# Expert choice and slot lists as one stage with the second attention's keys and values, and gathers with a place for every tile

**Profile.** How to read it: one execution, slowest core, us unless ns; L and a number is a source line. 1 busy time by engine, 2 the same in 40 slices (tenths; PEclk the granted TensorE clock), 3 DMA queues, 4 the chain that set the end, 5 groups by cost and what they waited for, 6 DMA issues and landing times. The chain is left out here.

```text
span 1403.5 us, 26250 instructions
## 1 busy us (share of the span) xinstructions
PE 1075.3 (77%) x8905; PEld 780.0 (56%) x8905; DVE 878.5 (63%) x2038; ACT 774.0 (55%) x1518; POOL 818.4 (58%) x1190
## 2 busy tenths in 40 slices
PE   5682588997449998535699878879997884999995
PEld 5431476664438887324466644647775552655563
DVE  6789869997541211434599968969996685333331
ACT  3378567887635454324588867648887541232221
POOL 5200437887335552846177759838887454688775
PEclk9796799999669999767799989999999996999998
DMA  3000010110138886212001111000110311455542
GB/s 117 9 0 0 3 17 15 20 21 12 50 103 241 242 227 177 55 38 48 6 15 21 21 24 16 1 3 17 21 20 17 150 38 42 93 103 101 105 92 22
DMA packets 98101, 81.63 MB, mean 58 GB/s; under 512 B 54585, under 2 KB 77122, under 8 KB 97714
## 3 DMA queue, kind: packets, MB, share of 16 engines
q1 hardware_dynamic: 82386, 62.19, 15.9%
q0 software_dynamic: 15584, 17.78, 7.5%
HBM read 56.69 MB, written 15.66 MB: 52 GB/s over the span
## 5 line engine op out<-in xcount | busy, mean ns | idle before, releaser
L1743 PE MATMUL ps<-topk_up_sb,topk_wu 128*128 128x512 f32 x256 | 121.0, 608 | 6.9 <-DVE topk_rank_a L1853 5.7
L1538 POOL DMA_INDIRECT out<-topk_shared,l3f_route_slots x64 | 100.9, 1576 | 20.0 <-issue 15.5
L1893 DVE TENSOR_TENSOR sb_xnT<-topk_ga,ps 128x512 f32<-128x512 f32 x64 | 44.0, 687 | 93.8 <-ACT topk_ga L1627 85.6
L1627 ACT ACTIVATE topk_ga<-ps 128x512 f32<-128x512 f32 x64 | 38.5, 602 | 115.5 <-PE ps L1743 79.9
L2252 ACT ACTIVATE l1f_g_h<-ps,l1f_g_wd 128x256 f32<-128x256 f32 (+1 forms) x156 | 61.5, 455 | 71.9 <-DMA l1f_g_wd<-l1f_W 37.9
L2283 DVE TENSOR_TENSOR l1f_g_y<-ps,l1f_g_wd 128x256 f32<-128x256 f32 (+1 forms) x39 | 15.6, 401 | 132.6 <-PE ps L2225 109.8
L2216 PE MATMUL ps<-l1f_g_xgT,l1f_g_wu 128*128 128x256 f32 (+1 forms) x312 | 70.7, 370 | 9.4 <-ACT l1f_g_xgT L2244 6.7
L2160 POOL DMA_INDIRECT l1f_g_xg<-l1f_rows,l1f_route_slots x71 | 67.9, 956 | 15.6 <-issue 10.5
L554 POOL TENSOR_TENSOR l2x_half<-l2x_prob 128x608 f32<-128x608 f32 x32 | 40.8, 1276 | 60.8 <-ACT l2x_prob L673 60.8
L1534 POOL DMA_INDIRECT topk_xg<-l3f_rows,l3f_route_slots x64 | 63.9, 998 | 19.7 <-issue 18.0
L1743 PEld LDWEIGHTS ps<-topk_up_sb,topk_wu 128*128 128x128 f32 x256 | 45.5, 193 | 50.7 <-issue 42.9
(11 more groups left out here) (526 smaller groups left out, 3396.0 us busy)
## 6 DMA issues: line engine op xcount, KB each, us to landing
l1f_g_wd<-l1f_W SPq DMA_DIRECT2D x39, 322.0 KB
l1f_g_wu<-l1f_W SPq DMA_DIRECT2D x39, 256.0 KB
topk_wu<-l3f_W SPq DMA_DIRECT2D x16, 512.0 KB
l1f_y_rows<-l1f_g_y SPq DMA_DIRECT2D x32, 128.0 KB
topk_wd<-l3f_W SPq DMA_DIRECT2D x16, 256.0 KB
l3f_rows<-l3f_route_own_rows SPq DMA_DIRECT2D x1, 2304.0 KB
sb_x<-x SPq DMA_DIRECT2D x8, 256.0 KB, 7.2
sb_l0f_up<-sb_l0f_up SPq DMA_DIRECT2D x128, 9.6 KB
```

The source lines that it names most:

```text
L1538: pool.indirect_dma_start(out=out_rows, out_offset=spot(g, i), in_=y[g % 2][:, i, :], in_offset=None, compute_op=ALU.add).then_inc(y_added ...
L1743: ins = pe.matmul(ps[:, 2 * (c % 2) + i, :], wu[g % W][:, (i * CX + c) * P:(i * CX + c + 1) * P], xgT[g % 2][:], start=True, stop=True)
```

**Starting point.**

| what | value |
|---|---|
| time, median of 3 runs | 1372.54 us (1369.9 to 1374.32) |
| span of the profiled execution | 1403.5 us |
| mean granted TensorE clock | 0.904 |
| 368.0 to 378.6 us, `top_two` | busy PE 0.00, DVE 7.57, ACT 1.51, POOL 0.58; clock 0.52 |
| 378.6 to 404.6 us, `slot_lists` | busy PE 8.32, DVE 20.82, ACT 11.97, POOL 1.88; clock 0.61 |
| 404.6 to 559.0 us, `chosen_experts` | busy PE 137.90, DVE 22.02, ACT 73.08, POOL 75.55; clock 0.97 |
| 559.0 to 693.0 us, `combine_project` | busy PE 66.44, DVE 54.04, ACT 49.55, POOL 68.00; clock 0.76 |

**Reference program.**

```python
def _L1_ffn_ref(x, Wp, sim_matrix, temperature, W1, b1, W2, b2):
    pn, sn = _l2norm(x @ Wp.T), _l2norm(sim_matrix)          # 8 experts
    gate_scores = pn @ sn.T / temperature
    top_v, top_i = jax.lax.top_k(gate_scores, 2)
    gate_probs = softmax(top_v)
    comb = sum(one_hot(top_i, E) * gate_probs[..., None], axis=-2)
    h = gelu(einsum('bsd,edf->ebsf', x, W1) + b1)
    eo = einsum('ebsf,efd->ebsd', h, W2) + b2
    return einsum('ebsd,bse->bsd', eo, comb)

def _L2_xattn_ref(x, ctx, Wq, Wkv, Wproj, q_gamma, k_gamma):   # 16 heads of 8
    q = rmsnorm(heads(x @ Wq), q_gamma)
    k, v = heads(ctx @ Wkv)
    k = rmsnorm(k, k_gamma)
    return merge(softmax(q @ k.T / sqrt(8)) @ v) @ Wproj

x = x + tanh(g_ffn[1])   * _L1_ffn_ref(_layernorm(x), ...)
x = x + tanh(g_xattn[2]) * _L2_xattn_ref(_layernorm(x), ctx_1024, ...)
```

**Modification.**

- `top_two` and `slot_lists` become one stage, `choose_slots`. TensorE counts the chosen experts as soon as VectorE has the sum of the two choices; the shares of the two experts (with their Exp) are made at the end of VectorE's program.
- In this stage TensorE and ScalarE also make layer 2's keys, their squared sums, and 6 of 8 blocks of values. The reciprocal root is a power of -0.5 on GpSimd, in place of Sqrt on ScalarE and a reciprocal on VectorE. Three of seven spreads of the root are made here.
- Two tables move from ScalarE to GpSimd; the product with the token number moves from VectorE to ScalarE.
- `chosen_experts` begins with the other four spreads and the seven products that norm the keys; its first product waits for them.
- `combine_project` keeps layer 2's last 2 blocks of values and layer 3's keys, ahead of the first block, and layer 3's values between the blocks. It has 32 gather buffers in place of 8, and GpSimd waits for no add.
- Layer 2's keys, values and weights get places that live through the three stages; some buffers share memory with tensors that are idle.

```diff
@@ choose_slots
+            def values(b):
+                sc.wait_ge(v_made, b + 1)
+                sc.activation(vall[:, b * BLK:(b + 1) * BLK], ps[0:KEYS, VALUE_BANK[b % 2], :], ACT.Copy).then_inc(v_kept, 1)
...
+            def by_token(p):
+                sc.wait_ge(hot_ready, p + 1)
+                sc.activation(hi_num[p][:, :, 0, :], hi_hot[p][:], ACT.Copy, scale=token[:]).then_inc(hi_half, 1)
...
+            sc.activation(hi_table[:], iota_hi[:].unsqueeze(1).broadcast_to([P, CH, NHI]), ACT.Copy).then_inc(table_ready, 1)
+            for c in range(4):
+                key(c)
+            sc.wait_ge(shifted, 1)
+            sc.activation(p2[:], p2[:], ACT.Exp).then_inc(exp_ready, 1)
+            for c in range(4, NK):
+                key(c)
+            sc.wait_ge(k_summed, NK)
+            sc.activation(kroot[:], ps[:, 7, 0:KB], ACT.Identity, bias=u["eps"][:]).then_inc(k_ready, 1)
+            for b in range(EARLY_VALUES):
+                values(b)
+            sc.wait_ge(iotas, 6)
+            widen(0)
+            widen(1)
+            by_token(0)
+            by_token(1)
@@ TensorE
+            for c in range(4):
+                key(c)
+                if c >= 1:
+                    key_sum(c - 1)
+            counts()
+            for c in range(4, NK + 1):
+                if c < NK:
+                    key(c)
+                key_sum(c - 1)
+            for b in range(EARLY_VALUES):
+                values(b)
             product(0)
             product(1)
+            pe.wait_ge(k_inverted, 1)
+            pe.wait_ge(v_kept, EARLY_VALUES)
+            for c in range(EARLY_SPREADS):
+                ins = pe.matmul(ps[:, 1 + c, 0:KB], u["to_features"][:, c, :], kroot[:], start=True, stop=True)
@@ GpSimd
+            pool.tensor_copy(lo_table[:], iota_lo[:].unsqueeze(2).broadcast_to([P, P, CH])).then_inc(lo_table_ready, 1)
+            pool.tensor_copy(tile_table[:], tile[:].unsqueeze(2).broadcast_to([P, CH, NHI])).then_inc(tile_table_ready, 1)
...
+            pool.tensor_tensor(kroot[:], kroot[:], power[:].broadcast_to([P, KB]), ALU.pow).then_inc(k_inverted, 1)
@@ VectorE
+            v.wait_ge(lo_table_ready, 1)
             low(0)
+            v.wait_ge(table_ready, 1)
             high(0)
+            high(1)
             low(1)
-            high(1)
@@ chosen_experts
+            for c in range(EARLY_SPREADS, NK):
+                ins = pe.matmul(ps[:, SPREAD_BANK[c], 0:KB], u["to_features"][:, c, :], u["kroot"][:], start=True, stop=True)
...
+                if g == 0:
+                    pe.wait_ge(k_normed, NK)
                 up(g)
@@ combine_project
-        yg, xn, qsq, qn = sbs("yg", [P, 2, D], R), ...
+        yg, xn, qsq, qn = sbs("yg", [P, 2, D], NT), ...
             for n in range(NT):
-                if n >= R:
-                    pool.wait_ge(added, n - R + 1)
                 pool.wait_ge(load_step, n + 1)
...
-                    pool.indirect_dma_start(out=yg[n % R][:, c, :], out_offset=None, in_=t["y_rows"],
+                    pool.indirect_dma_start(out=yg[n][:, c, :], out_offset=None, in_=t["y_rows"],
...
+            for b in range(EARLY_VALUES, NBLK):
+                values(b)
+            for c in range(NK):
+                later_key(c)
             for b in range(NBLK):
-                if b >= 1:
-                    key_spread(b - 1)
                 turn(b)
                 if b >= 1:
                     turn_query(b - 1)
-                if b + 1 < NBLK:
-                    values(b + 1)
-                if b < NK:
-                    later_key(b)
                 query(b)
                 later_values(b)
```

More of the change, by code:

```diff
@@ L39 @@
 S_BANKS = [(0, 6), (6, 6), (12, 4)]
+KEY_CHUNK = 352
+EARLY_VALUES = 6
+EARLY_SPREADS = 3
 INV_2PI = 0.15915494309189535
@@ L1208, in _ @@
                 sp.wait_ge(shared_here, 16)
+            else:
+                sp.dma_start(t["w_next"][:], d["l2x_W"]).then_inc(loads, 16)
+                sp.dma_start(t["cols"][:, 0:2], d["l2x_gamma"]).then_inc(loads, 16)
+                sp.wait_ge(loads, 32)
         moving = w[:, 128:256 + E] if norm else w[:, 256:256 + P]
@@ L1326, in _ @@
                 v.tensor_tensor(t["scores"][:, :, 0:E], raw[:], norms[:].unsqueeze(2).broadcast_to([P, NT, E]), ALU.mult)
[L1329 to L1378, removed]
@@ L1932, in _, with choose_slots @@
             weigh(E - 1)
-def slot_lists(nc, u, stage, E, NG, two_choices):
+def choose_slots(nc, u, d, stage, E, NG, gate_at, layer):
     RW = D
@@ L1949, in slot_lists @@
     NC = 2
+    NK = NT * KEYS // KEY_CHUNK
+    KB = KEY_CHUNK
     with ExitStack() as ctx:
         s = Sems(nc, ctx, stage + "slots")
[L1952 to L1956, removed]
+        steps, sel_ready, sums, iotas, lo_ready, hot_ready, hi_ready, hi_half, listed, taken = (
+            s.one("steps"), s.one("sel_ready"), s.one("sums"), s.one("iotas"), s.two("lo_ready"), s.one("hot_ready"), s.one("hi_ready"),
+            s.one("hi_half"), s.one("listed"), s.one("taken"))
+        table_ready, lo_table_ready, tile_table_ready, sized, shifted, exp_ready = (
+            s.one("table_ready"), s.one("lo_table_ready"), s.one("tile_table_ready"), s.one("sized"), s.one("shifted"), s.one("exp_ready"))
+        rank_ready, zero_ready, power_ready, stored = s.one("rank_ready"), s.one("zero_ready"), s.one("power_ready"), s.one("stored")
+        k_made, k_squared, k_kept, k_summed, k_ready, k_inverted, k_spread, v_made, v_kept = (
+            s.one("k_made"), s.one("k_squared"), s.one("k_kept"), s.one("k_summed"), s.one("k_ready"), s.one("k_inverted"),
+            s.one("k_spread"), s.one("v_made"), s.one("v_kept"))
         def sb(name, shape, dt=F32):
             return ctx.enter_context(nc.sbuf_tensor(f"{stage}_slots_{name}", shape, dt))
+        top_rank, work, best = (sb(n, [P, NT, E]) for n in ("top_rank", "work", "best"))
+        one, two = u["hots"]
+        v1, v2, found, p1, p2 = (sb(n, [P, NT]) for n in ("v1", "v2", "found", "p1", "p2"))
+        sc_ = u["scores"][:, :, 0:E]
+        over_e = lambda a: a[:].unsqueeze(2).broadcast_to([P, NT, E])
         rows, zero = u["own_rows"], sb("zero", [P, RW])
@@ L1964, in slot_lists @@
         iota_lo, iota_hi, reset, iota_g = sb("iota_lo", [P, P]), sb("iota_hi", [P, NHI]), sb("reset", [P, 2, E]), sb("iota_g", [P, NB + 1 + SINGLES])
+        power = sb("power", [P, 1])
         token, spare_row = sb("token", [P, 1]), sb("spare_row", [P, NHI])
-        lo_hot = [sb(f"lo_hot{p}", [P, P, CH], BF16) for p in range(2)]
+        idle = u["xnT"][:].bitcast(BF16)
+        lo_hot = [idle[:, p * P * CH:(p + 1) * P * CH].rearrange("p (l n) -> p l n", n=CH) for p in range(2)]
         lo_table, lo_16 = sb("lo_table", [P, P, CH], BF16), sb("lo_16", [P, NC * CH], BF16)
@@ L1978, in slot_lists @@
         eid = sb("eid", [P, NB + SINGLES])
+        ksq = [sb(f"ksq{p}", [P, KB]) for p in range(2)]
         ps = u["ps"]
+        kroot, kT, vall, wn = u["kroot"], u["kT_next"], u["vall_next"], u["w_next"]
         sel = u["sel"]
@@ L1984, in slot_lists @@
         wide = dict(channel_multiplier=0, allow_small_or_imprecise_dtypes=True)
+        tiles = lambda b: range(b * TB, (b + 1) * TB)
+        VALUE_BANK = (0, 3)
         @block.gpsimd
@@ L2003, in _ @@
             by_tile = lambda a: a.rearrange("(n p) f -> p n f", p=P)
-            sp.wait_ge(iotas, 1)
+            sp.dma_start(by_tile(u["rows"][0:NTOK, :]), rows[:]).then_inc(stored, 16)
+            sp.wait_ge(zero_ready, 1)
             sp.dma_start(by_tile(u["rows"][NTOK:NTOK + BLK, :]), zero[:].unsqueeze(1).broadcast_to([P, TB, RW])).then_inc(stored, 16)
-            sp.dma_start(by_tile(u["rows"][0:NTOK, :]), rows[:]).then_inc(stored, 16)
             sp.wait_ge(stored, 32)
@@ L2010, in _ @@
         def _(sc):
[L2011 to L2019, removed]
@@ L2020, in _, with key @@
-            sc.activation(tile_table[:], tile[:].unsqueeze(2).broadcast_to([P, CH, NHI]), ACT.Copy).then_inc(table_ready, 1)
-            for p in range(2):
+            def key(c):
+                sc.wait_ge(k_made, c + 1)
+                if c >= 2:
+                    sc.wait_ge(k_summed, c - 1)
+                sc.activation(ksq[c % 2][:], ps[:, 5 + c % 2, 0:KB], ACT.Square).then_inc(k_squared, 1)
+                sc.activation(kT[:, c * KB:(c + 1) * KB], ps[:, 5 + c % 2, 0:KB], ACT.Copy).then_inc(k_kept, 1)
@@ L2022, in _, with widen @@
+            def values(b):
+                sc.wait_ge(v_made, b + 1)
+                sc.activation(vall[:, b * BLK:(b + 1) * BLK], ps[0:KEYS, VALUE_BANK[b % 2], :], ACT.Copy).then_inc(v_kept, 1)
+            def widen(p):
                 sc.wait_ge(hi_found, 1)
                 sc.activation(hi_wide[p][:], hi[:, p * CH:(p + 1) * CH].unsqueeze(2).broadcast_to([P, CH, NHI]), ACT.Copy).then_inc(hi_spread, 1)
-            take(0, 1)
+            def by_token(p):
+                sc.wait_ge(hot_ready, p + 1)
```

(145 more changed lines are left out.)

93 lines of the change are left out of this document (36 added, 57 removed).

**After the run.** Change in run time: +3.0%.

The changed kernel takes 1412.21 us (median of 4 executions, 1408.62 to 1414.43) and the one before 1371.22 us (1367.47 to 1374.32). The ratio is 1.030 (95% interval 1.027 to 1.033): slower by 41 us. The profiled execution of the changed kernel has a span of 1406.9 us and took 1408.62 us, so this profile can be read against the times.

The account below looks back on a forecast made before the run. The prediction took the gathers' pace of 1.30 us to set the combine stage before and after. Its terms, -4 us in combine, +2 in choice and -2 in the experts, sum to -4 us: 1368 us, range 1350 to 1378 us.

Parts of the forecast that it names:

- the sum of the merged stage: Choice stage merged with layer 2's keys and values: gains and losses together make it end net 2 us later.
- the strongest way to slower: Combine stage: stall real, caused by gathers in flight now without a pause; blocks stay behind them, 1382 us; slower overall 0.22.
- the sum of the choices and the scan: Choice stage path of 3.8 us: with the barrier gone and the shares put off, some 1.5 us go.
- taking a product from VectorE: Choice stage: VectorE gives a product away, which saves 1.5 us.
- ScalarE widens the high digits later: Choice stage: ScalarE makes six value blocks first, so widening the high digits starts some 3 us later.
- the three products behind the slot list: End of the choice stage: three spreads behind the last product add 2 us before the next stage.
- a warmer clock: Start of the experts' stage: the first products, at a warmer clock, give back 2 us.
- the 36 us of idle ScalarE: Combine stage: ScalarE standing still for 22.6 and 13.3 us, taken mostly for something the timed runs don't have.
- GpSimd's pace of 1.30 us a gather: Combine stage: 81.6 us over 63 steps, untouched by the change, sets this stage before and after.
- a real share of the pause: Combine stage: 3 us saved for whatever stall is real.
- a shorter tail: Combine stage: 1 us saved in the tail by taking away the waits and moving keys out.

**Why the prediction was wrong: a new operation without a price stood on the path.**

The prediction said 1368 us (1350 to 1378), most likely faster; the change made the kernel slower, 1412 us against 1371 us.

**The main cause.** The change makes the reciprocal root of the key sums by a power of -0.5 on GpSimd, over 128x352 elements. That one instruction takes 56.8 us, from 388.5 to 445.3 us. TensorE needs it for three products that end the merged stage, and no engine enters the next stage before them. The slots were ready at 407.95 us, so TensorE stood idle for 38.8 us and the others for about 37 us, and the experts' stage began at 450.1 us. With the power alone put back to a square root on ScalarE (0.56 us) and a reciprocal on VectorE (2.34 us), the experts' stage began at 409.65 us and the kernel took 1373.6 us against 1367.8 us for the one before, ratio 1.003 (1.001 to 1.005), where the whole change has 1.030. So nearly the whole loss is the power. The rest of the change gained nothing either: it was forecast to save 4 us.

**The step that failed: the sum of the merged stage.** It counted what was removed and what was moved, and gave the new way of making the root no term. The change takes away a square root and a reciprocal and puts in a power. The first two have rows in the trace of before:

```profile
576.11 0.55 ACT L2489 ACTIVATE l2x_c_kroot<-ps,sb_eps 128x352 f32<-128x352 f32 x1
...
579.06 2.34 DVE L2565 RECIPROCAL l2x_c_kroot<-l2x_c_kroot 128x352 f32<-128x352 f32 x1
```

The power has none in that whole trace, and the sum passed over it as if it hid behind other work. It began 18 us before TensorE had done its last product for the slot list (388.47 to 406.58), and it would have hidden had it cost less than that; it cost 56.8 us. Neither the strongest way to slower, gathers that hold ScalarE back, nor the range had room for it.

**Why it is slow.** Cut into four pieces of 88 columns, the power took 14.35 to 14.70 us for each, the first beside busy engines and the last alone, and the kernel took 1412.8 us in its one execution. The cost is the operation's own and grows with the columns, 161 ns for each in the whole instruction (56.84 us over 352). GpSimd's plain arithmetic is far cheaper: the trace of before has additions of two inputs on that engine (the line gives busy us, then mean ns of one), 2.1 ns a column:

```profile
L554 POOL TENSOR_TENSOR l2x_half<-l2x_prob 128x608 f32<-128x608 f32 x32 | 40.8, 1276 | 60.8 <-ACT l2x_prob L673 60.8
```

So the power costs some 77 times as much for a column as an addition. The Trainium skill (GPSIMD Engine Reference, section 3.1) gives about 2.6 cycles for each element of a two-input operation on GpSimd; with its 1.2 GHz that would be an estimate of 0.8 us for 352 columns. The additions agree with it, and the power, at some 70 times that estimate, does not. Nor is it the exponent read as a broadcast: GpSimd's two table copies read broadcasts too, and one took 3.60 us for 4096 columns. What GpSimd does inside the power no run shows.

**The other terms of that stage.** The prediction had the merged stage end 2 us later: 1.5 us won between the sum of the choices and the scan that follows it, 1.5 us won by taking a product from VectorE, 3 us lost because ScalarE widens the high digits later, and 2 us lost for the three products behind the slot list. Measured from the end of the scores to the start of the experts' stage, the kernel before took 35.5 us (369.06 to 404.60), the changed one 79.9 us (370.22 to 450.12), the one with the old root 38.7 us (370.93 to 409.65), and with the copies moved behind the sum as well 36.8 us (370.32 to 407.10). So without the power the merge costs 3.2 us, where 2 us were forecast, in these parts:

- From the scores to the sum of the choices it takes 3.5 us longer. Two VectorE products that lay beside GpSimd's table copies took 3.50 and 2.18 us in place of 0.42 us each, which is 4.8 us on the path that no term stood for; 1.4 us came back because the shares are now made later.
- From the sum to the scan 1.8 us are left (381.55 to 383.36) of 3.8 us: a gain of 2.0 us where 1.5 us were forecast.
- From the scan to the finished slot list it takes 1.2 us longer with the old root, where the forecast had 1.5 us (3 less 1.5). In the changed kernel ScalarE began to widen the high digits 2.6 us after they were found (390.98 to 393.54).
- From the slot list to the next stage it takes 0.5 us longer and not 2 us. The three products take 1.99 us with the old root, but they run beside VectorE's last steps on the list. In the changed kernel, at a granted clock of 0.50, they take 3.89 us.

**The experts.** The prediction gave back 2 us here, because the first products would run at a warmer clock. That step failed too. The next lines give the first 4 us of this stage and the stretch from 6 to 10 us, in the kernel before with only its gather waits gone (start 405.16), with the old root (409.65) and in the changed kernel (450.12). The columns are the length; busy us and count of TensorE's products, TensorE's weight loads, VectorE, ScalarE and GpSimd; the granted clock (0.50 is the level of 1.2 GHz); the DMA share and GB/s:

```profile
405.16:409.16 4.00, 0.00 (x0) 0.00 (x0) 0.00 (x0) 1.48 (x2) 2.96 (x6) 0.68 0.48 157
411.16:415.16 4.00, 3.31 (x8) 2.46 (x9) 0.00 (x0) 1.33 (x3) 3.24 (x5) 0.50 0.94 318
...
409.65:413.65 4.00, 2.60 (x8) 1.44 (x8) 3.53 (x7) 1.48 (x2) 2.95 (x6) 1.00 0.48 158
415.65:419.65 4.00, 3.48 (x9) 2.57 (x10) 0.00 (x0) 1.33 (x3) 3.24 (x5) 0.50 0.89 303
...
450.12:454.12 4.00, 2.60 (x8) 1.44 (x8) 3.53 (x7) 1.49 (x2) 2.94 (x6) 1.00 0.50 149
456.12:460.12 4.00, 2.33 (x6) 1.69 (x7) 0.00 (x0) 0.79 (x2) 3.26 (x5) 0.53 0.94 302
```

Both changed kernels do run the first 4 us of this stage at a granted clock of 1.00. But TensorE then waits for the first gathered rows, which it turns 5.9 us into the stage with the old root and 6.2 us in the kernel before, and in the stretch that follows the granted clock is 0.50 in both; VectorE begins its first result 16.0 and 16.1 us in. The whole stage takes 154.6 us with the old root against 155.9 us and 156.9 us in two profiles with the old choice stage; that gain of 1 to 2 us is not made at the first products, and where it comes from is not shown. In the changed kernel the stage takes 157.0 us (450.12 to 607.12); its first gathered rows are turned 7.2 us in and its first result begins 17.1 us in, which is about 1 us of the difference; the rest is not explained.

**The combine stage.** The prediction took the 36 us of idle ScalarE in the profile of before (one wait of 22.6 us, three of 13.3 us together) mostly for something of that one execution, and GpSimd's pace of 1.30 us a gather for the bound. Both held. With 32 buffers and no waits put into the kernel before, and nothing else, the time was 1368.1 us against 1367.8 us, ratio 1.000 (0.997 to 1.003), and its profile shows no such pause: the stage took 101.4 us from its first instruction to the next stage (561.1 to 662.5), where the profile of before had 132.9 us (561.49 to 694.34). In the changed kernel it takes 100.4 us (607.12 to 707.54), and in the profiles of its three variants (the old root, the old root with later copies, the power in pieces) 101.6, 100.9 and 102.8 us. So the part with the most room in the profile was worth nothing, and moving keys and values out of this stage nothing that these profiles can tell from zero, since the gathers' pace stayed at 1.31 us. The prediction had 4 us there, 3 of them for a real share of the pause; that share is nil, and the 1 us for a shorter tail isn't seen.

**The sum as it came out**, stage by stage, against the kernel before with only its gather waits gone, a profile of 1363.5 us that agrees with its timed runs: +44.4 us in choice and slots (79.9 less 35.5), +1.1 us in the experts (157.0 less 155.9), -1.0 us in combine, together +44.5 us; the two profiled spans differ by 43.4 us (1406.9 less 1363.5), and the times by 41 us. All but about 3 us of the choice and slots term is the power (79.9 less 38.7 is 41.2 us).

**What to carry to other kernels.**

Before an operation moves to another engine or turns into another function, look for a row of that very function on that engine; if the trace has none, it belongs into the forecast as a rival with its slack beside it (here 18 us), and the first thing to measure is that instruction alone. A waiting time in one profiled execution is worth something only if the span agrees with the timed runs: here span and median differed by 31 us, nearly the size of the pause. Work laid beside a critical engine isn't free for being on another engine: here two table copies on GpSimd cost VectorE 4.8 us, and 1.8 us when they were placed where VectorE mostly waits. And a warmer clock at the start of a stage is worth something only if the engine has work at that moment; here TensorE waited for gathered rows until 6 us into the stage, and the granted clock was back at 0.50 when they came.

**What the runs showed of the hardware that I had not expected.**

- A power on GpSimd costs 161 ns for each column of 128 partitions (56.84 us over 352), the same in pieces (163 ns), where an addition of two inputs costs it 2.1 ns (1276 ns over 608). A VectorE reciprocal of the same 128x352 takes 2.34 us and a ScalarE square root 0.56 us.
- Some VectorE operations wait while GpSimd copies. A product of 128x256 with two SBUF inputs took 3.50 us in place of 0.42, and ended at 377.02 us, 0.28 us after the first copy; the next one took 2.18 us and ended at 379.23 us, 0.27 us after the second. With the copies 4 us later both were at 0.42 us and an operation of 8 columns took 2.01 us in place of 0.17. A scan that reads PSUM and one SBUF tensor stayed at 0.69 us beside a copy (380.03 us). The Trainium skill (SBUF — State Buffer, "Who interferes with whom") states that a VectorE instruction with two SBUF inputs, or one in a two-port mode, and a GpSimd instruction that reads SBUF exclude each other, whichever comes first; these rows agree.
- The power didn't do that, though it too reads SBUF: beside it VectorE's products kept their length, one of 128x2272 in bf16 at 1.34 us (1.33 before) and one of 128x256 at 0.62 us (0.59). The same section says that the pair is held for the whole instruction; for these 57 us that wasn't so.
